# The state's decay inside VectorE's update, the base inverse turned by a DMA transpose, and new orders for all queues

## The chip, the cores and the metric

The kernel runs on one core of one Trainium2 chip. The metric is the device time of one execution in microseconds, the median of the runs. The core has five engines that each work through a list of instructions of their own, in the order in which the program gives them, and wait for each other at semaphores: TensorE (PE, with its weight loads as PEld), VectorE (DVE), ScalarE (ACT), GpSimd (POOL) and SyncE (SP). In this kernel SP does nothing but issue DMAs. The operations of the four computing engines run beside one another.

## The reference

A block of a macaron network: a feed-forward layer, a gated delta-rule attention, and the feed-forward layer again, over x of 8 sequences x 512 tokens x 256 channels, all in float32. What the change touches is the attention, with 16 heads of 128 channels:

```python
def step(St, inp):
    q_, k_, v_, a_, b_ = inp
    sk = jnp.einsum('bhij,bhj->bhi', St, k_)
    err = sk - v_
    Sn = a_[..., None, None] * St - b_[..., None, None] * err[..., None] * k_[..., None, :]
    o_ = jnp.einsum('bhij,bhj->bhi', Sn, q_)
    return (Sn, o_)
```

q, k and v come from x by a projection, a causal convolution of four taps and a silu; a_ (the decay) and b_ (the strength) come from x by two small projections and a sigmoid. The output is normalised for each head, gated, and multiplied by Wo.

## The kernel before, in words

**Tiling.** The recurrence is computed in chunks of C = 128 tokens, so that each sequence has NC = 4 chunks, and for U = 4 heads at a time, so that there are SEQ = 8 x 4 = 32 sequences of four heads and STEPS = 128 tasks t = 0 ... 127; t % 4 is the chunk within the sequence. The tile of a task is 128 partitions x 4 heads x 128, that is 128x512 in the profile. The first feed-forward layer runs ahead (`first_phase`), the last one behind.

**One task.** TensorE makes the Gram product of the keys (`gram_k`), VectorE multiplies it by the decays (`system`, L1843), and GpSimd makes three things of it: the matrix minus the identity in half precision (`system16`, L1318), its part in 2x2 blocks, which is the transposed base of the inverse (`first_inverse`, L1330, tile tt16), and the remainder (`system_low`, L1340). The triangular inverse is then built by doubling in six levels: TensorE (`level_a`, L3683), VectorE's masking (`level`, L1864), TensorE (`level_b`, L3695 and L3697), ScalarE's copy back (`level`, L2841). The levels keep both the inverse (t16) and its transpose (tt16), so level 0 wants the base turned as well: TensorE multiplies tt16 by the identity into PSUM (`first_inverse`, L3670, four matmuls) and ScalarE copies that to t16 (`first_inverse`, L2824). With the inverse come a first solution (L3744, L2858), the check of it (L3754 to L3756), the residual (L1874), the correction (L3766) and the corrected rows w (`corrected`, L1881). ScalarE scales them by the decay to the end of the chunk (`w_decayed`, L2809) and rounds them (`w_high`, L2818), GpSimd makes the low half (`w_low`, L1377), TensorE multiplies by the keys, which a DMA has transposed (`turn_k`, L1148; `update`, L3775 to L3777), and the new state z is that product plus the old state times its decay over the chunk.

**The state.** For the tasks with 0 < t % 4 < 3 (64 of 128) GpSimd computes zs = z * decay (`state`, L1385), with the decay broadcast from the tile cum, and VectorE adds the product out of PSUM (`new_state`, L1891). For t % 4 == 0 VectorE copies the product (L1893), and for t % 4 == 3 there is no new state. `state_k` (L3722) and `read` (L3792) of the next task read z. The scalings of k and q by the same tile cum (`scaled_k`, L1354, and `scaled_q`, L1368) are skipped for t % 4 == 0, and `w_low` and `update` for t % 4 == 3.

**Beside it.** TensorE projects the tasks to come, six matmuls of 512 columns for each of four tiles a step (`project`, L3862, in three parts of two matmuls), ScalarE and VectorE convolve them (`acc` L2732, `tap` L1932) and ScalarE applies the silu (L2742). VectorE makes all decays of a task by one scan (`decays`, L1834) over a tile loaded by `load_decay` (L1127) and the strengths that GpSimd spreads (`strengths`, L1303). The output is normalised (`statistics` L1901, `root` L1392 to L1397, `normed` L2865), turned (L3806), scaled (`affine`, L2875), gated (`gated`, L1424), split (L2884, L1431) and multiplied by Wo (L3829).

**What sets the order.** Nothing at run time: the order of each queue is written out by hand. Each engine has a `step(s)` that lists its operations with their offsets, used for s = 9 ... STEPS - 15; the steps ahead of it and behind it are written out one call at a time. Each operation waits for the semaphores of what it reads and of what it overwrites. There are two buffers for the inverse (tasks t and t + 2 share one, and one PSUM bank), one for cum, z, zs and the decays. SP's queue is in order too: a DMA whose wait is not met holds up all behind it.

## Time and profile before

| | us |
|---|---|
| median of 3 runs | 2328.44 |
| lowest and highest run | 2328.22, 2330.05 |
| the profiled execution, its own time | 2329.14 |
| its span in the trace | 2327.4 |
| granted TensorE clock, mean share of full speed | 0.996 |

The page's shares of busy time are those of the whole span. An engine's busy time is the union of its instructions' times; matmuls are pipelined, so that a matmul of 128 columns is shown with 219 ns while the next one starts 55 ns after it. A "mean ns of one" is therefore not what one more costs. L12 is line 12 of the kernel. In a row of waits, the first name is who waited, the arrow points to what ended the wait.

### The profile page before, as it was taken

What the parts mean: (1) busy time and instruction counts of PE and PEld (TensorE: products, weight loads), DVE (VectorE), ACT (ScalarE), POOL (GpSimd) and SP (SyncE); (2) the same over time, 40 slices, a digit from 0 to 9 for tenths busy, and PEclk for the clock granted to TensorE, in tenths of its full rate; (3) what the DMA queues carried; (4) which work ended last, traced back from release to release, by engine and by line L of the source; (5) the groups of instructions that cost most, each with busy time, mean ns of one, the idle gap of its engine ahead of it and who ended that gap; (6) DMA issues with size and microseconds to landing.
All of it is one profiled execution on the core that took longest, in us unless ns stands there. A gap on an engine that the chain in (4) does not pass through costs nothing.

```text
span 2327.4 us, 66772 instructions
## 1 busy us (share of the span) xinstructions
PE 2209.8 (95%) x25520; PEld 1665.2 (72%) x25520; DVE 2011.9 (86%) x4283; ACT 2042.2 (88%) x4148; POOL 2078.2 (89%) x2159
## 2 busy tenths in 40 slices
PE   4999999999999999999999999999999999999999
PEld 2555677777777777777777777777777777777765
DVE  8888998888988888888888889888898888998644
ACT  3876899999999999999999999999999999899865
POOL 4875799999999999999999999999999999999975
PEclk8999999999999999999999999999999999999999
DMA  5342122222322222212321222212322232222001
GB/s 140 124 148 72 39 52 42 39 48 47 63 62 52 47 47 47 45 36 47 83 46 49 47 48 47 40 41 65 65 57 39 46 68 47 47 38 47 22 28 46
DMA packets 174236, 128.93 MB, mean 55 GB/s; under 512 B 122848, under 2 KB 135136, under 8 KB 173792
## 3 DMA queue, kind: packets, MB, share of 16 engines
q1 hardware_dynamic: 173920, 124.66, 24.0%
q8 instruction: 205, 3.36, 0.6%
q14 instruction: 111, 0.91, 0.1%
HBM read 85.69 MB, written 13.77 MB: 43 GB/s over the span
## 4 chain that ended last, share of the span: by engine, by line
POOL 41%; PE 31%; issue 13%; ACT 9%; DVE 5%; DMA 0%; SPq 0%; POOLq 0%; ACTq 0%; DVEq 0%
PE bank L3862 7%; POOL k_wide L1318 4%; POOL k_narrow L1385 4%; POOL k_wide L1377 4%; POOL k_narrow L1424 4%; PE bank L3931 3%; POOL a_q L1414 3%; POOL k_narrow L1368 3%; POOL a_k L1405 3%; POOL k_narrow L1354 3%; POOL k_solve L1431 3%; POOL a_rstd L1395 3%; POOL k_diag L1303 2%; PE bank L3829 2%; PE bank L831 2%
## 5 line engine op out<-in xcount | busy, mean ns | idle before, releaser
L1932 DVE SCALAR_TENSOR_TENSOR k_rows<-bank,k_prm,k_rows 128x511 f32<-128x511 f32 (+2 forms) x1152 | 850.1, 740 | 10.2 <-ACT k_rows L2732 4.4
L3862 PE MATMUL bank<-k_z,k_kqv 128*128 128x512 f16 x2304 | 634.0, 380 | 5.6 <-DVE k_rows L1932 4.1
L2841 ACT ACTIVATE k_wide<-bank 128x512 f16<-128x512 f32 x640 | 383.6, 600 | 83.0 <-PE bank L3697 82.4
L1864 DVE TENSOR_TENSOR k_y<-bank,k_masks 128x256 f16<-128x256 f32 x768 | 317.6, 414 | 15.0 <-PE bank L3683 14.0
L2732 ACT ACTIVATE k_rows<-bank,k_prm 128x512 f32<-128x512 f32 x384 | 299.0, 779 | 19.4 <-PE bank L3862 19.0
L3697 PE MATMUL bank<-k_wide,k_y 128*128 128x64 f16 x3072 | 271.1, 193 | 0.1
L1424 POOL TENSOR_TENSOR k_narrow<-k_narrow,k_rows 128x512 f32<-128x512 f32 x128 | 204.3, 1596 | 54.2 <-ACT k_narrow L2875 54.0
L3697 PEld LDWEIGHTS bank<-k_wide,k_y 128*128 128x128 f16 x3072 | 206.7, 98 | 43.4 <-DVE k_y L1864 1.5
L3695 PE MATMUL bank<-k_y,k_wide 128*128 128x64 f16 x2560 | 236.1, 193 | 0.9 <-DVE k_y L1864 0.7
L3683 PEld LDWEIGHTS bank<-k_wide 128*128 128x128 f16 x3072 | 169.6, 97 | 90.2 <-ACT k_wide L2841 74.0
L3862 PEld LDWEIGHTS bank<-k_z,k_kqv 128*128 128x128 f16 x2304 | 175.9, 98 | 81.1 <-issue 6.6
L2742 ACT ACTIVATE k_rows<-k_rows 128x512 f32<-128x512 f32 x384 | 228.4, 627 | 0.4 <-DVE k_rows L1932 0.4
L3683 PE MATMUL bank<-k_wide 128*128 128x64 f16 x3072 | 214.7, 193 | 5.0 <-ACT k_wide L2841 2.1
L3695 PEld LDWEIGHTS bank<-k_y,k_wide 128*128 128x128 f16 x2560 | 191.0, 98 | 25.6 <-DVE k_y L1864 8.7
L3862 PE MATMUL bank<-k_z,k_gate 128*128 128x512 f16 x768 | 207.3, 378 | 0.0
L2865 ACT ACTIVATE k_narrow<-bank,a_shift,a_rstd 128x128 f32<-128x128 f32 x512 | 192.8, 463 | 3.5 <-POOL a_shift L1397 1.5
L3829 PE MATMUL bank<-k_wo,k_solve 128*128 128x256 f16 x1536 | 188.5, 272 | 0.2
L3793 PE MATMUL bank<-k_solve,k_wide 128*128 128x128 f32 x1024 | 182.7, 275 | 0.1
L1318 POOL TENSOR_TENSOR k_wide<-k_solve,k_ident 128x512 f16<-128x512 f32 x128 | 163.2, 1275 | 7.9 <-DVE k_solve L1843 7.7
L1834 DVE TENSOR_TENSOR_SCAN a_prod<-a_decay,k_diag 128x516 f32<-128x516 f32 x128 | 161.8, 1264 | 0.3
L1405 POOL TENSOR_TENSOR a_k<-k_rows,a_k 128x512 f16<-128x512 f32 x128 | 149.7, 1170 | 10.6 <-ACT a_k L2778 10.6
L1330 POOL TENSOR_TENSOR k_wide<-k_wide,k_mask0t 128x512 f16<-128x512 f16 x128 | 149.2, 1166 | 9.6
(176 smaller groups left out, 6863.8 us busy)
## 6 DMA issues: line engine op xcount, KB each, us to landing
a_decay<-decay_rows SPq DMA_DIRECT2D x128, 258.0 KB, 4.1
k_solve<-cumulative_rows SPq DMA_DIRECT2D x96, 258.0 KB, 3.7
weight_pairs<-k_wide SPq DMA_DIRECT2D x15, 512.0 KB, 3.0
k_kqv<-weight_pairs SPq DMA_DIRECT2D x9, 512.0 KB, 4.5
stream<-in_L_attn_x SPq DMA_DIRECT2D x8, 512.0 KB, 7.7
out<-stream SPq DMA_DIRECT2D x7, 512.0 KB, 2.9
k_rows<-in_L_attn_Wk SPq DMA_DIRECT2D x4, 512.0 KB, 4.6
k_rows<-in_L_attn_Wq SPq DMA_DIRECT2D x4, 512.0 KB, 5.2
```

The lines of the kernel that those rows point to most:

```text
L1318: nc.gpsimd.tensor_tensor(am16[:, par], at[:, :, :], all_units(ident[:, :]), ALU.subtract).then_inc(m["pool_am"], 1)
L1424: nc.gpsimd.tensor_tensor(oa[:, :, :], oa[:, :, :], gb[:, n % 2, :, c * C:(c + 1) * C], ALU.mult).then_inc(m["pool_og"], 1)
L1864: nc.vector.tensor_tensor(even(y16[:, j], mb), bank[LEV[par]][:, 0:U * C // 2].rearrange("p (u b m) -> p u b m", u=U, m=mb), masks[:, j].r ...
L1932: nc.vector.scalar_tensor_tensor(out=dst[:, d:S], in0=bank[PJ[j % 2]][:, 0:S - d], scalar=prm[:, i, U * (n // B) + u, TAPS - 1 - d:TAPS - ...
L2732: nc.scalar.activation((kb, qb, vb)[i][:, n % 2, u], bank[PJ[j % 2]][:, :], ACT.Identity, bias=prm[:, i, h, TAPS:], scale=prm[:, i, h, TAP ...
L2742: nc.scalar.activation(dst, dst, ACT.Silu).then_inc(m[f"act_silu{j}"], 1)
L2841: nc.scalar.activation(both, bank[LEV[par]][:, :].rearrange("p (two b m) -> p two b m", two=2, m=mb), ACT.Copy).then_inc(m[f"act_lev{par}" ...
L3683: mm = pe.matmul(at_half(LEV[par], 0, u), am16[:, par, u], halves(t16[par][:, u], mb, 0), start=True, stop=True)
L3695: pe.matmul(at_half(LEV[par], 0, u), tt16[par][:, u], halves(y16[:, j, u], mb, 0), start=True, stop=True)
L3697: mm = pe.matmul(at_half(LEV[par], half, u), y16[:, j, u], halves(tt16[par][:, u], mb, 1), start=True, stop=True)
L3829: mm = pe.matmul(bank[SUM][:, 0:H], o[:, u], wo16[:, wh, u], start=(u == 0 and wh == 0 and o is oh), stop=(u == U - 1 and wh == 1))
L3862: mm = pe.matmul(bank[PJ[j % 2]][:, :], wt, z16[:, zh, k, cols], start=(x == 0), stop=(x == 5))
```

## The change

What it does: (1) `state` is gone from GpSimd, with its tile zs. VectorE's `new_state` now computes z = z * last + product in place, by four `scalar_tensor_tensor` of 128 columns, one for each head, with the decay as a scalar of each partition; a new ScalarE operation, `state_ends`, copies these four scalars out of cum into a small tile. (2) The base inverse is turned by a DMA transpose on SP's queue (`turn_base`), from tt16 straight to t16; TensorE's and ScalarE's `first_inverse` are gone, and `level_a(t, 0)` waits for the DMA. (3) The orders of all six lists are other ones, in `step` and in the calls written out ahead of it and behind it. On GpSimd `query_low` moves from the end of the step to the place between `system16` and `first_inverse`, `scaled_k` from the first half to the end of the step before (of task s - 1 in place of s - 2), `strengths` to s in place of s + 1. The core of the diff, without the calls that are written out:

```diff
@@ -1005,8 +1005,8 @@
     mix = wide[:, 2].rearrange("p (a u c) -> p a u c", a=2, u=U)
     wd = wide[:, 3, 0:U * C].rearrange("p (u c) -> p u c", u=U)
     w2 = wide[:, 3, U * C:].bitcast(F16).rearrange("p (w u c) -> p w u c", w=2, u=U)
-    kt16 = sb("kt16", [P, KR, 2, U, C], F16); ends = sb("ends", [P, 2, U])
-    kg, qg, z, zs, on, oa = (narrow[:, i].rearrange("p (u c) -> p u c", u=U) for i in range(6))
+    kt16 = sb("kt16", [P, KR, 2, U, C], F16); ends = sb("ends", [P, 2, U]); last = sb("last", [P, 2, U])
+    kg, qg, z, on, oa = (narrow[:, i].rearrange("p (u c) -> p u c", u=U) for i in (0, 1, 2, 4, 5))
     at, wv = (solve[:, i * U * C:(i + 1) * U * C].rearrange("p (u c) -> p u c", u=U) for i in range(2))
     rhs16, res16, oh, ol = (solve[:, (2 * U + i * U // 2) * C:(2 * U + (i + 1) * U // 2) * C].bitcast(F16)
                             .rearrange("p (u c) -> p u c", u=U) for i in range(4))
@@ -1016,12 +1016,12 @@
     rstd = sb("rstd", [P, U]); shift = sb("shift", [P, U]); nmean = sb("nmean", [P, U])
 
     names = dict(
-        dma="decay cum pairs kt",
-        pe="gram0 gram1 l0 y0 y1 t0 t1 vt kz w0 aw corr ot o upd wo pj0 pj1 pj2 pj3",
+        dma="decay cum pairs kt base0 base1",
+        pe="gram0 gram1 y0 y1 t0 t1 vt kz w0 aw corr ot o upd wo pj0 pj1 pj2 pj3",
         dve="scan at mix y0 y1 res w z mv out " + " ".join(f"{k}{j}" for k in ("tap", "conv") for j in range(PER)),
-        act="rhs16 w16 ends wd t0 lev0 lev1 on oa oh kh qh gate one "
+        act="rhs16 w16 ends last wd lev0 lev1 on oa oh kh qh gate one "
             + " ".join(f"{k}{j}" for k in ("acc", "silu") for j in range(PER)),
-        pool="diag am tt al kg qg zs kl ql var og ol wl",
+        pool="diag am tt al kg qg kl ql var og ol wl",
     )
     m = {f"{e}_{n}": sem(f"{e}_{n}") for e, v in names.items() for n in v.split()}
     a_rows, g_rows, w_saved, w_pairs = scratch
...
@@ -1134,7 +1134,7 @@
                 sp.wait_ge(ready["down"], MT * B)
             need(sp, m["pool_kg"], nz(t))
             need(sp, m["pool_qg"], nz(t))
-            need(sp, m["pool_zs"], nzs(t))
+            need(sp, m["act_last"], nzs(t))
             sp.dma_start(cum[:, :, :].rearrange("p u x -> p (u x)"), g_rows[t:t + 1].broadcast_to([P, U * CX]))\
                 .then_inc(m["dma_cum"], 16)
 
...
@@ -1147,6 +1147,16 @@
             need(sp, m["pe_upd"], nk(t) - KR + 1)
             sp.dma_start(kt16[:, nk(t) % KR].rearrange("p w u c -> p (w u) c"),
                          k16[:, :, :, :].rearrange("p w u c -> p (w u c)"), transpose=True).then_inc(m["dma_kt"], 16)
+
+        def turn_base(t):
+
+            if not known(t):
+                return
+            par = t % 2
+            sp.wait_ge(m["pool_tt"], t + 1)
+            need(sp, m[f"pe_y{par}"], NL * (t // 2))
+            sp.dma_start(t16[par], tt16[par].rearrange("p u c -> p (u c)"), transpose=True)\
+                .then_inc(m[f"dma_base{par}"], 16)
 
         def load_pairs(s):
 
@@ -1170,9 +1180,10 @@
             sp.dma_start(pair_tiles(kit, x), w_pairs[x]).then_inc(m["dma_pairs"], 16)
 
         def step(s):
+            load_cum(s + 1)
             turn_k(s + 2)
-            load_cum(s + 1)
             load_decay(s + 3)
+            turn_base(s + 2)
             load_pairs(s)
             load_last(s)
 
...
@@ -1376,15 +1410,6 @@
             need(pool, m["pe_upd"], nk(t))
             nc.gpsimd.tensor_tensor(w2[:, 1], wd[:, :, :], w2[:, 0], ALU.subtract).then_inc(m["pool_wl"], 1)
 
-        def state(t):
-
-            if not known(t) or not 0 < t % NC < NC - 1:
-                return
-            pool.wait_ge(m["dma_cum"], 16 * (nz(t) + 1))
-            pool.wait_ge(m["dve_z"], nk(t))
-            nc.gpsimd.tensor_tensor(zs[:, :, :], z[:, :, :], bc(cum[:, :, C], D),
-                                    ALU.mult).then_inc(m["pool_zs"], 1)
-
         def root(t):
             if not known(t):
                 return
@@ -1433,18 +1458,17 @@
 
         def step(s):
             system16(s - 1)
+            query_low(s - 1)
             first_inverse(s - 1)
             w_low(s - 3)
-            scaled_k(s - 2)
             low(s - 4)
             root(s - 3)
-            system_low(s - 1)
             scaled_q(s - 2)
             key_low(s)
-            state(s - 2)
+            system_low(s - 1)
+            strengths(s)
             gated(s - 3)
-            strengths(s + 1)
-            query_low(s)
+            scaled_k(s - 1)
 
         def root2(e):
 
...
@@ -1885,10 +1898,15 @@
                 return
             dve.wait_ge(m["pe_upd"], nk(t) + 1)
             if t % NC:
-                dve.wait_ge(m["pool_zs"], nzs(t) + 1)
+                dve.wait_ge(m["act_last"], nzs(t) + 1)
+                dve.wait_ge(m["dve_z"], nk(t))
                 if edge(t):
                     dve.wait_ge(m["pe_o"], t + 1)
-                nc.vector.tensor_tensor(z[:, :, :], zs[:, :, :], units(SUM), ALU.add).then_inc(m["dve_z"], 1)
+                for u in range(U):
+                    ins = nc.vector.scalar_tensor_tensor(
+                        out=z[:, u], in0=z[:, u], scalar=last[:, nzs(t) % 2, u:u + 1],
+                        in1=bank[SUM][:, u * D:(u + 1) * D], op0=ALU.mult, op1=ALU.add)
+                ins.then_inc(m["dve_z"], 1)
             else:
                 nc.vector.tensor_copy(z[:, :, :], units(SUM)).then_inc(m["dve_z"], 1)
 
@@ -1936,29 +1954,29 @@
                 .then_inc(m[f"dve_tap{j}"] if d < TAPS - 1 else m[f"dve_conv{j}"], 1)
 
         def step(s):
+            system(s - 1)
             residual(s - 3)
             level(s - 2, 2)
-            system(s - 1)
             corrected(s - 3)
             tap(s + 2, 0, 1)
             level(s - 2, 3)
             tap(s + 2, 0, 2)
             tap(s + 2, 0, 3)
             statistics(s - 3)
+            level(s - 2, 4)
+            aggregated(s - 3)
             tap(s + 2, 1, 1)
-            aggregated(s - 3)
             new_state(s - 3)
+            mixing(s - 1)
             tap(s + 2, 1, 2)
-            level(s - 2, 4)
+            level(s - 1, 0)
             tap(s + 2, 1, 3)
-            mixing(s - 1)
-            level(s - 1, 0)
+            level(s - 2, 5)
             tap(s + 2, 2, 1)
-            level(s - 2, 5)
+            output(s - 4)
             tap(s + 2, 2, 2)
-            output(s - 4)
+            level(s - 1, 1)
             tap(s + 2, 2, 3)
-            level(s - 1, 1)
             decays(s)
 
         def stats2(e):
...
@@ -2796,6 +2814,15 @@
             nc.scalar.activation(ends[:, nk(t) % 2], prod[:, :].rearrange("p (u x) -> p u x", u=U)[:, :, C], ACT.Copy)\
                 .then_inc(m["act_ends"], 1)
 
+        def state_ends(t):
+
+            if not known(t) or not 0 < t % NC < NC - 1:
+                return
+            act.wait_ge(m["dma_cum"], 16 * (nz(t) + 1))
+            if known(t - NC):
+                act.wait_ge(m["dve_z"], nk(t - NC) + 1)
+            nc.scalar.activation(last[:, nzs(t) % 2], cum[:, :, C], ACT.Copy).then_inc(m["act_last"], 1)
+
         def w_decayed(t):
 
             if not known(t) or t % NC == NC - 1:
@@ -2817,12 +2844,6 @@
             need(act, m["pe_upd"], nk(t))
             nc.scalar.activation(w2[:, 0], wd[:, :, :], ACT.Copy).then_inc(m["act_wd"], 1)
 
-        def first_inverse(t):
-            if not known(t):
-                return
-            act.wait_ge(m["pe_l0"], t + 1)
-            nc.scalar.activation(t16[t % 2], units(LEV[t % 2]), ACT.Copy).then_inc(m["act_t0"], 1)
-
         half = U * C // 2
 
         def level(t, j):
@@ -2884,31 +2905,31 @@
             nc.scalar.activation(oh[:, :, :], oa[:, :, :], ACT.Copy).then_inc(m["act_oh"], 1)
 
         def step(s):
+            level(s - 1, 0)
+            level(s - 2, 5)
+            right_side(s - 2)
             affine(s - 3)
+            row_ends(s - 1)
+            one(s + 1)
             first_solution(s - 2)
+            level(s - 1, 1)
             silu(s + 2, 1)
-            level(s - 1, 1)
+            gate(s + 2)
             query_high(s)
-            gate(s + 2)
             acc(s + 3, 0)
             level(s - 1, 2)
             w_decayed(s - 2)
             w_high(s - 2)
+            level(s - 1, 3)
             high(s - 3)
             acc(s + 3, 1)
-            one(s + 2)
-            level(s - 1, 3)
-            silu(s + 3, 0)
             silu(s + 2, 2)
             key_high(s + 1)
-            first_inverse(s)
+            silu(s + 3, 0)
+            level(s - 1, 4)
+            state_ends(s - 1)
             acc(s + 3, 2)
-            level(s - 1, 4)
             normed(s - 2)
-            level(s, 0)
-            right_side(s - 1)
-            level(s - 1, 5)
-            row_ends(s)
 
         def z_normed(e):
 
...
@@ -3656,27 +3666,18 @@
                 mm = pair_products(units(TURN)[:, u], k16, q16, u)
             mm.then_inc(m["pe_gram1"], 1)
 
-        def first_inverse(t):
+        def level_a(t, j):
+
             if not known(t):
                 return
-            par = t % 2
-            pe.wait_ge(m["pool_tt"], t + 1)
-            if t == 0:
+            par, mb = t % 2, LEVELS[j]
+            if t == 0 and j == 0:
                 pe.wait_ge(ready["hidden"], MT * B)
-            if t == 1:
+            if t == 1 and j == 0:
                 pe.wait_ge(ready["scaled"], KT * B)
-            need(pe, m[f"act_lev{par}"], NL * (t // 2))
-            for u in range(U):
-                mm = pe.matmul(units(LEV[par])[:, u], tt16[par][:, u], ident16[:, :], start=True, stop=True)
-            mm.then_inc(m["pe_l0"], 1)
-
-        def level_a(t, j):
-
-            if not known(t):
-                return
-            par, mb = t % 2, LEVELS[j]
             if j == 0:
-                pe.wait_ge(m["act_t0"], t + 1)
+                pe.wait_ge(m[f"dma_base{par}"], 16 * (t // 2 + 1))
+                need(pe, m[f"act_lev{par}"], NL * (t // 2))
             else:
                 pe.wait_ge(m[f"act_lev{par}"], NL * (t // 2) + j)
             for u in range(U):
@@ -3864,43 +3865,42 @@
                 mm.then_inc(m[f"pe_pj{j}"], 1)
 
         def step(s):
-            level_b(s - 1, 0)
-            project(s + 2, 3, 0)
-            project(s + 2, 3, 1)
-            level_b(s - 2, 5)
-            out_turned(s - 3)
-            level_a(s - 1, 1)
-            project(s + 2, 3, 2)
-            first_solution(s - 2)
+            gram_k(s)
             project(s + 3, 0, 0)
-            level_b(s - 1, 1)
+            check_solution(s - 2)
+            level_a(s - 1, 2)
             project(s + 3, 0, 1)
-            check_solution(s - 2)
             project(s + 3, 0, 2)
-            level_a(s - 1, 2)
-            gram_k(s)
+            project(s + 3, 1, 0)
             correction(s - 2)
             level_b(s - 1, 2)
-            project(s + 3, 1, 0)
             project(s + 3, 1, 1)
+            project(s + 3, 1, 2)
             level_a(s - 1, 3)
-            project(s + 3, 1, 2)
             read(s - 2, 0, U // 2)
+            level_b(s - 1, 3)
             read(s - 2, U // 2, U)
-            level_b(s - 1, 3)
             gram_q(s)
+            level_a(s - 1, 4)
             project(s + 3, 2, 0)
             project(s + 3, 2, 1)
             update(s - 2)
-            first_inverse(s)
-            level_a(s - 1, 4)
+            level_b(s - 1, 4)
+            v_turned(s - 1)
             project(s + 3, 2, 2)
-            v_turned(s - 1)
-            state_k(s - 1)
-            level_b(s - 1, 4)
             level_a(s, 0)
             output(s - 3)
             level_a(s - 1, 5)
+            state_k(s - 1)
+            level_b(s, 0)
+            project(s + 3, 3, 0)
+            level_b(s - 1, 5)
+            out_turned(s - 2)
+            level_a(s, 1)
+            project(s + 3, 3, 1)
+            project(s + 3, 3, 2)
+            first_solution(s - 1)
+            level_b(s, 1)
```

## Rows read from the trace of the kernel before

**Rows 1.** The page: span, and busy time of each engine.

```profile
span 2327.4 us, 66772 instructions
...
PE 2209.8 (95%) x25520; PEld 1665.2 (72%) x25520; DVE 2011.9 (86%) x4283; ACT 2042.2 (88%) x4148; POOL 2078.2 (89%) x2159
```

**Rows 2.** Four steps: stretch, length, busy PE, PEld, DVE, ACT, POOL; clock, DMA.

```profile
1207.15:1222.35 15.20, 14.34 (x187) 11.18 (x186) 12.91 (x29) 14.04 (x29) 14.72 (x17) 1.00 0.21 45
1222.35:1236.15 13.80, 13.69 (x173) 10.54 (x172) 13.20 (x30) 12.59 (x27) 11.43 (x13) 1.00 0.22 56
1236.15:1252.38 16.23, 15.71 (x198) 12.34 (x196) 14.84 (x33) 15.54 (x35) 15.99 (x17) 1.00 0.23 62
1252.38:1268.60 16.22, 15.36 (x195) 12.18 (x194) 13.91 (x31) 14.78 (x31) 15.98 (x18) 1.00 0.23 52
```

**Rows 3.** Waits from 400 to 2000 us: total, times, longest.

```profile
DVE k_narrow L1891 <- PE bank L3777: 81.6, 52, 1.6
PE bank L3775 <- POOL k_wide L1377: 57.2, 76, 0.9
POOL k_narrow L1424 <- ACT k_narrow L2875: 49.7, 52, 1.7
```

**Rows 4.** Timeline of GpSimd and of VectorE's scan: start, length, line.

```profile
1201.77 1.22 DVE L1834 TENSOR_TENSOR_SCAN a_prod<-a_decay,k_diag 128x516 f32<-128x516 f32 x1
...
1201.81 2.02 POOL L1385 TENSOR_TENSOR k_narrow<-k_narrow,k_solve 128x512 f32<-128x512 f32 x1
1203.80 1.27 POOL L1424 TENSOR_TENSOR k_narrow<-k_narrow,k_rows 128x512 f32<-128x512 f32 x1
...
1217.98 1.22 DVE L1834 TENSOR_TENSOR_SCAN a_prod<-a_decay,k_diag 128x516 f32<-128x516 f32 x1
...
1218.33 1.94 POOL L1424 TENSOR_TENSOR k_narrow<-k_narrow,k_rows 128x512 f32<-128x512 f32 x1 [0.24 <-ACT k_narrow L2875]
```

**Rows 5.** Line L1385, `state`, from 400 to 2000 us: its lengths.

```profile
L1385 POOL TENSOR_TENSOR k_narrow<-k_narrow,k_solve x52: 1051/2011/2027, 402.8 to 1981.7; 128x512 f32<-128x512 f32 x52
```

**Rows 6.** The groups of operations that price the parts, 400 to 2000 us.

```profile
L1891 DVE TENSOR_TENSOR k_narrow<-k_narrow,bank 128x512 f32<-128x512 f32 x52 | 35.7, 687 | 81.6 <-PE bank L3777 81.6
L1917 DVE SCALAR_TENSOR_TENSOR stream<-bank,stream 128x256 f32<-128x256 f32 x105 | 43.4, 413 | 0.0
L2824 ACT ACTIVATE k_wide<-bank 128x512 f16<-128x512 f32 x104 | 61.5, 591 | 16.7 <-PE bank L3670 16.7
L2796 ACT ACTIVATE a_ends<-a_prod 128x4 f32<-128x4 f32 x78 | 20.0, 256 | 0.0
```

**Rows 7.** Timeline around one update, base turn and first level, three engines.

```profile
1208.50 1.16 POOL L1330 TENSOR_TENSOR k_wide<-k_wide,k_mask0t 128x512 f16<-128x512 f16 x1
1209.62 1.16 POOL L1377 TENSOR_TENSOR k_wide<-k_wide 128x512 f16<-128x512 f32 x1
...
1207.31 0.63 ACT L2818 ACTIVATE k_wide<-k_wide 128x512 f16<-128x512 f32 x1
...
1210.92 0.22 PE L3775 MATMUL bank<-k_wide,a_kt 128*128 128x128 f16 x1 [0.86 <-POOL k_wide L1377]
...
1211.59 0.39 PE L3670 MATMUL bank<-k_ident,k_wide 128*128 128x128 f16 x4
1211.81 0.28 PE L3683 MATMUL bank<-k_wide 128*128 128x64 f16 x4
...
1213.92 0.28 PE L3683 MATMUL bank<-k_wide 128*128 128x64 f16 x4
```

**Rows 8.** The DMA transpose of the keys (L1148): issue, then landing.

```profile
L1148 SPq DMA_TRANSPOSE a_kt<-a_k x96: 1231/1233/2351, 219.1 to 2162.6; - x96
...
DMA to landing us min/median/max: 3.0/3.1/6.6
```

**Rows 9.** Loads on the same queue, the page: issues, KB each, us to landing.

```profile
a_decay<-decay_rows SPq DMA_DIRECT2D x128, 258.0 KB, 4.1
k_solve<-cumulative_rows SPq DMA_DIRECT2D x96, 258.0 KB, 3.7
```

More of the change, by code:

```diff
@@ L1596, in _ @@
         w_low(5)
-        scaled_k(6)
         low(4)
         root(5)
+        scaled_q(6)
+        system_low(7)
+        strengths(8)
         key_low(8)
-        system_low(7)
-        state(6)
-        scaled_q(6)
         gated(5)
-        strengths(9)
-        query_low(8)
+        scaled_k(7)
         for s in range(9, STEPS - 14):
             step(s)
-        low(STEPS - 18)
         system16(STEPS - 15)
         first_inverse(STEPS - 15)
+        query_low(STEPS - 15)
+        strengths(STEPS - 14)
@@ L1638, in _ @@
         scaled_q(STEPS - 14)
-        state(STEPS - 14)
         system_low(STEPS - 13)
-        strengths(STEPS - 11)
         gated(STEPS - 15)
-        query_low(STEPS - 12)
         system16(STEPS - 12)
         first_inverse(STEPS - 12)
+        query_low(STEPS - 12)
+        scaled_k(STEPS - 13)
+        w_low(STEPS - 14)
         low(STEPS - 15)
-        w_low(STEPS - 14)
-        scaled_k(STEPS - 13)
         root(STEPS - 14)
+        system_low(STEPS - 12)
+        key_low(STEPS - 11)
@@ L1650, in _ @@
+        strengths(STEPS - 11)
         scaled_q(STEPS - 13)
-        key_low(STEPS - 11)
+        gated(STEPS - 14)
         query_low(STEPS - 11)
-        system_low(STEPS - 12)
-        strengths(STEPS - 10)
-        gated(STEPS - 14)
         system16(STEPS - 11)
         first_inverse(STEPS - 11)
+        system_low(STEPS - 11)
+        low(STEPS - 14)
         root(STEPS - 13)
-        low(STEPS - 14)
-        system_low(STEPS - 11)
+        key_low(STEPS - 10)
+        scaled_k(STEPS - 11)
@@ L1675, in _ @@
         query_low(STEPS - 9)
-        gated(STEPS - 12)
+        system16(STEPS - 9)
+        first_inverse(STEPS - 9)
         low(STEPS - 12)
-        state(STEPS - 11)
-        system16(STEPS - 9)
-        strengths(STEPS - 8)
-        first_inverse(STEPS - 9)
         w_low(STEPS - 11)
@@ L1695, in _ @@
         w_low(STEPS - 10)
-        strengths(STEPS - 7)
+        root(STEPS - 10)
+        low(STEPS - 11)
+        key_low(STEPS - 7)
         system_low(STEPS - 8)
-        root(STEPS - 10)
+        scaled_q(STEPS - 9)
+        strengths(STEPS - 6)
         query_low(STEPS - 7)
-        key_low(STEPS - 7)
-        scaled_q(STEPS - 9)
         gated(STEPS - 10)
@@ L3323, in _ @@
-        first_solution(STEPS - 12)
+        level(STEPS - 12, 3)
+        one(STEPS - 9)
+        key_high(STEPS - 10)
+        level(STEPS - 12, 4)
+        right_side(STEPS - 12)
+        acc(STEPS - 8, 2)
+        normed(STEPS - 13)
+        level(STEPS - 12, 5)
+        level(STEPS - 11, 0)
+        state_ends(STEPS - 11)
+        first_solution(STEPS - 12)
+        affine(STEPS - 13)
+        level(STEPS - 11, 1)
+        query_high(STEPS - 10)
         silu(STEPS - 8, 0)
         gate(STEPS - 8)
+        acc(STEPS - 7, 0)
```

2410 lines of the change are left out of this document (1189 added, 1221 removed).

## The prediction

> **What bounds the kernel now.** The shares of the whole span [rows 1] name TensorE, 95%, but with the other three at 86 to 89% they settle nothing: in a software pipeline the question is which list is full in which step. So I went on to the views in this order. First the length of a step: from 400 to 2000 us 104 tasks pass (L2824 runs 104 times there [rows 6]), 15.38 us each. The timeline of GpSimd shows that they are not alike but repeat in fours, because the operations that skip a chunk skip it by t % 4. One such group, cut at `system16`, takes 15.20 + 13.80 + 16.23 + 16.22 = 61.45 us [rows 2]. In the two long steps GpSimd is busy for 15.99 of 16.23 and 15.98 of 16.22 us and the rest is spread over the gaps between instructions: it never waits. These two are the steps with `state`. In the third step, 15.20 us, it waits 0.24 us [rows 4], in the fourth, 13.80 us, it is idle for 2.4 us, and TensorE is busy for 13.69 of 13.80.
>
> Then the waits: TensorE stands before `update` until `w_low` is done, 76 times, 57.2 us in the 26 groups of that stretch, so 2.2 us in each; VectorE stands before `new_state` because `update` is late, 81.6 us [rows 3]. What makes `w_low` late is not its input: the rounding that it reads ends at 1207.31 + 0.63 = 1207.94, and `w_low` starts at 1209.62 [rows 7]. It stands behind `system16` and `first_inverse` in GpSimd's list. So GpSimd's full list sets two steps of four and, by `w_low`, costs TensorE 0.5 to 0.9 us in three; the rest is TensorE's own work, 14.34 + 13.69 + 15.71 + 15.36 = 59.10 us in a group [rows 2].
>
> **Part 1, `state` leaves GpSimd.** It is shown with 2.01 us [rows 5], but that isn't what it costs. At 1201.81 it takes 2.02 us while VectorE's scan runs (1201.77, 1.22 us), and `gated` behind it 1.27; where there is no `state`, the next scan (1217.98) falls on `gated`, which then takes 1.94 [rows 4]. The shortest `state` is 1.051 us [rows 5]. Whatever GpSimd runs under the scan is some 0.7 to 0.95 us longer; that stretch stays and moves to the neighbour, and 1.05 us is what goes. That is 64 x 1.05 = 67 us of GpSimd's time, 2.10 in a group, where a sum with the shown length would have 64 x 2.01 = 129 us. The page "SBUF — State Buffer" of the Trainium skill (section "SBUF: two separate sides") gives a rule for it: VectorE and GpSimd share a pair of ports, and a VectorE operation with two SBUF inputs, as this scan is, locks out a GpSimd operation that reads SBUF. By that rule, the trace agrees, the stretch moves to the neighbour.
>
> The four new VectorE operations read z from SBUF and the product from PSUM, as the taps do, under which GpSimd's operations keep their length. Their price: the nearest row is 128x256 of the same kind, 0.413 us [rows 6]. Four of 128 columns lie between 4 x 0.413 / 2 = 0.83 less the overlap of neighbours, say 0.6, and 4 x 0.413 = 1.65 us, in place of 0.687. I take 0.95, a quarter microsecond more in two steps of four; between the ends it is nearer to the low one since half the columns are half the work. VectorE's busiest step goes from 14.84 to 15.1 [rows 2]; a part of that lies in the 1.6 us that it waits before `new_state` today. `state_ends` is a copy of four columns, 0.256 us as `row_ends` is [rows 6], in ScalarE's list ahead of an `acc` and `normed`; it is paid by what part 2 takes off. What waits for it is the next load of cum on SP. SP's order is now cum, k's transpose, decay, base; if `state_ends` came late, all four would.
>
> **Part 2, the base is turned by a DMA.** TensorE loses four matmuls a task. The next operation starts 0.22 us after the first of them (1211.59 and 1211.81 [rows 7]), 0.88 us in a group. ScalarE loses 0.591 us a task and the wait ahead of it, 16.7 us in all [rows 6], which is a gain on an engine that has idle time already. SP issues 128 more DMAs. An issue occupies SP for 1.23 us and lands 3.1 us after it began, for the keys' transpose, of twice the size [rows 8]; SP has the room. Is the 3.1 us hidden? Today `first_inverse` on GpSimd is done at 1209.66, and `level_a(t, 0)` starts at 1213.92 [rows 7]: 4.26 us, most of it other TensorE work. The landing needs 3.1 and a semaphore, 3.3 us. But `query_low`, 1.16 us like its neighbours, now stands between `system16` and `first_inverse`, and GpSimd is a microsecond further ahead: 4.26 - 1.16 + 1.05 = 4.15 against 3.3. Hidden, with 0.85 us to spare, which a landing like the decays' 4.1 [rows 9] would use up. This is bounded by a gain of nothing and the 6.6 us of the longest landing, 2.5 us a task.
>
> The page "VectorE: DVE Perf Modes" of the Trainium skill (section "The three transpose paths") speaks against this part: it has 390 ns for a 128x128 block on TensorE and 1309 ns by the DMA crossbar, and advises TensorE. By its figure four blocks would take an estimated 5.2 us one after the other. The trace disagrees: eight blocks land in 3.1 us [rows 8].
>
> **Part 3, the orders.** The move that counts is `scaled_k`, which skips t % 4 == 0: a step earlier, it now leaves its gap in the 15.20 us step, where GpSimd was nearly full (some 1.1 us less there), and fills the 13.80 us step, where it had 2.4 us idle. It also needs cum a step earlier. The load can go when `scaled_q` of the task before is done; behind `scaled_q` stand `key_low`, `system_low`, `strengths` and `gated`, three of some 1.1 us [rows 7] and one of 1.27 to 1.94 [rows 4], 4.6 us or more, against a landing of 3.7 [rows 9]. Hidden. `scaled_k` and all the others keep their lengths and counts.
>
> **The sum**, for a group of four steps. TensorE's stall before `update`, 2.2 us, goes: each is at most 0.9 us and `w_low` comes 1.05 us earlier. In its place the next to come late is TensorE's own list. The base turn: -0.88. VectorE's longer update and a late base here and there: +0.2. That is -2.9, to 58.55 us, in which TensorE would be busy for 59.10 - 0.88 = 58.2 and GpSimd for 58.13 - 2.1 = 56.0, so both fit. There are 26 groups from 400 to 2000 us, -75 us. The other 24 tasks run in the ramps, where other work stands beside them, and I give these six groups 1 us each, -6. Together -81. The profiled execution's own 2329.1 becomes 2248; that lies 0.7 us above the median of the runs, which makes no difference.
>
> **The rivals.**
> (1) Better than that, -4 us a group: TensorE's 59.10 holds pipeline tails (four matmuls are shown with 0.39 us and cost 0.22 [rows 7]), so its true floor is some 0.9 lower, and the new orders may reach it: -104 - 6 = 2219. Against it: four lists, all busy for over 93% of 58.55 us then, rarely mesh that well.
> (2) GpSimd's gain is half lost: once it is ahead, it waits for others, as `gated` does today for ScalarE, 49.7 us [rows 3], or as `w_low` would for its rounding. Then half of the 67 us is left and nothing else: 2295.
> (3) The slow one: the base lands late. SP's queue is in order, and the transpose shares the DMA engines with two 258 KB loads. If it lands after 5.35 us, halfway between 4.1 and 6.6 [rows 8, 9], TensorE stands 5.5 - 4.15 = 1.35 us before each `level_a(t, 0)`, which eats the 0.73 us a task of gain and 0.6 more: 104 x 0.6 = 62 us, 2391. It turns into a loss from a landing of 4.7 us on. For it: the landing of a base isn't in the trace. Against: 96 transposes with a median of 3.1.
> (4) No change: GpSimd's list isn't the bound but only full, and the recurrence (`state_k` through to `new_state`) takes as long as the step. Against it, 1.7 us between the end of the rounding and `w_low` [rows 7], which is slack inside that loop.
>
> **How the numbers follow.** The forecast 2248 has 0.55, (1) 0.10, (2) 0.20, (3) 0.11, (4) 0.04. The range reaches from (1) with a little more in the ramps, 2214, up over (2) to 2318; (3) and the worst of (4) stay outside. A measurement of this kernel can tell 0.2%, 5 us, from no change: faster 0.85, the same 0.04, slower 0.11.
>
> **What the profile would show.** Right: steps of about 15.2, 14.2, 13.6 and 15.2 us; no wait of L3775 for L1377 above 10 us; `gated` at 2.0 us in all tasks, since the scan always falls on it or on one neighbour, and GpSimd's busy time near 2078 - 67 = 2011 us, not 1950; the base landing in 3.1 us or less with no wait of `level_a` for it; VectorE's four operations at 0.25 us each and no GpSimd operation longer under them. Wrong: a new wait of TensorE at L3683 for the DMA (rival 3), GpSimd idle more than 3 us in a group with TensorE still waiting (rival 2), or a granted clock below 1.00 in the steady part, which today is at the full 2.4 GHz [rows 2].

## The result, and the profile after

The changed kernel takes 2349.8 us (median of 4 runs, 2347.2 to 2352.1) against 2328.6 us for the kernel before: a ratio of 1.009, 95% interval 1.0072 to 1.0107. The profiled execution has a span of 2347.1 us against 2327.4. So the change costs 21 us, where 81 us less were forecast. The page of the changed kernel, its busy times, to be read beside [rows 1]:

```profile
span 2347.1 us, 66128 instructions
...
PE 2230.3 (95%) x25008; PEld 1646.3 (70%) x25008; DVE 2116.4 (90%) x4475; ACT 1980.7 (84%) x4084; POOL 2000.5 (85%) x2095
```

GpSimd has lost 78 us, where 67 were forecast, and ScalarE 62. But VectorE is busy for 105 us more. The same group of four steps as in [rows 2], again cut at `system16` (columns as there):

```profile
1258.76:1275.16 16.40, 15.85 (x196) 12.53 (x197) 15.15 (x35) 14.44 (x31) 15.06 (x16) 1.00 0.29 70
1275.16:1290.47 15.31, 15.25 (x186) 11.74 (x183) 14.46 (x32) 14.03 (x31) 12.93 (x16) 1.00 0.15 32
1290.47:1305.24 14.77, 14.10 (x168) 10.39 (x168) 14.17 (x30) 12.31 (x26) 12.78 (x13) 1.00 0.24 64
1305.24:1320.69 15.45, 14.87 (x180) 11.11 (x180) 14.88 (x31) 14.14 (x32) 15.03 (x16) 1.00 0.18 46
```

The group takes 61.93 us, 0.5 more than before. GpSimd is now idle for 6.1 us in it (61.93 - 55.79), and VectorE (third busy number) has gone from 54.86 to 58.65. The granted clock is 1.00 in all four. Where VectorE's 3.8 us come from, the operations by shape show, 400 to 2000 us of the changed kernel (busy us, mean ns | idle before):

```profile
L1847 DVE TENSOR_TENSOR_SCAN a_prod<-a_decay,k_diag 128x516 f32<-128x516 f32 x104 | 195.4, 1879 | 9.2 <-ACT a_ends L2814 8.3 <-POOL k_diag L1337 0.8
L1906 DVE SCALAR_TENSOR_TENSOR k_narrow<-k_narrow,a_last,bank 128x128 f32<-128x128 f32 x204 | 57.3, 343 | 9.4 <-PE bank L3778 9.4
L1449 POOL TENSOR_TENSOR k_narrow<-k_narrow,k_rows 128x512 f32<-128x512 f32 x103 | 158.1, 1535 | 42.9 <-ACT k_narrow L2896 42.6
L1388 POOL TENSOR_TENSOR k_narrow<-k_rows,k_solve 128x512 f32<-128x512 f32 x77 | 137.2, 1782 | 0.0
```

The scan, 1.22 us in [rows 4], now has a mean of 1.88 us: 0.66 us more in each task, 2.6 in a group. `gated` (L1449) got shorter, and `scaled_k` (L1388) went from 1.18 to 1.78 us. Both in the kernel before, in the same stretch:

```profile
L1424 POOL TENSOR_TENSOR k_narrow<-k_narrow,k_rows 128x512 f32<-128x512 f32 x104 | 169.7, 1632 | 49.7 <-ACT k_narrow L2875 49.7
L1354 POOL TENSOR_TENSOR k_narrow<-k_rows,k_solve 128x512 f32<-128x512 f32 x78 | 92.2, 1182 | 0.0
```

The timeline of four engines shows how, in three steps of the changed kernel:

```profile
1271.76 1.22 DVE L1847 TENSOR_TENSOR_SCAN a_prod<-a_decay,k_diag 128x516 f32<-128x516 f32 x1
...
1271.79 2.27 POOL L1449 TENSOR_TENSOR k_narrow<-k_narrow,k_rows 128x512 f32<-128x512 f32 x1 [0.93 <-ACT k_narrow L2896]
...
1286.38 0.78 ACT L2896 ACTIVATE k_narrow<-bank,k_lnb,k_lnwn 128x512 f32<-128x512 f32 x1
1287.05 0.22 ACT L2814 ACTIVATE a_ends<-a_prod 128x4 f32<-128x4 f32 x1
...
1287.25 1.27 POOL L1449 TENSOR_TENSOR k_narrow<-k_narrow,k_rows 128x512 f32<-128x512 f32 x1 [0.27 <-ACT k_narrow L2896]
...
1287.46 2.14 DVE L1847 TENSOR_TENSOR_SCAN a_prod<-a_decay,k_diag 128x516 f32<-128x516 f32 x1 [0.16 <-ACT a_ends L2814]
...
1290.31 0.68 DVE L1887 TENSOR_TENSOR k_solve<-bank,k_solve 128x512 f16<-128x512 f32 x1
1290.47 1.27 POOL L1352 TENSOR_TENSOR k_wide<-k_solve,k_ident 128x512 f16<-128x512 f32 x1 [1.95 <-DVE k_solve L1856]
...
1291.04 0.40 PE L3767 MATMUL bank<-k_solve,k_wide 128*128 128x128 f16 x4 [0.58 <-DVE k_solve L1887]
...
1302.28 2.02 DVE L1847 TENSOR_TENSOR_SCAN a_prod<-a_decay,k_diag 128x516 f32<-128x516 f32 x1
...
1303.17 2.11 POOL L1388 TENSOR_TENSOR k_narrow<-k_rows,k_solve 128x512 f32<-128x512 f32 x1
```

At 1271.76 the scan starts 0.03 us ahead of `gated`: the scan keeps its 1.22 us and `gated` takes 2.27. At 1287.25 `gated` starts 0.21 us ahead of the scan: `gated` keeps its 1.27 us and the scan takes 2.14, and then GpSimd itself waits 1.95 us for VectorE, which is late. Whoever comes first keeps its length, and the other one pays. The price can be paid twice: at 1303.17 `scaled_k`, behind a `gated` that had won, starts under the stretched scan and takes 2.11 us. From 400 to 2000 us of the changed kernel `gated` starts first in 77 of 104 tasks, by 0.2 us at the median, and these 77 scans are all longer than 1.4 us; in the kernel before it never starts first. The page "SBUF — State Buffer" of the Trainium skill (section "SBUF: two separate sides") has this as a rule: the one of the two that starts first has the port pair for its whole instruction. The trace agrees in both directions on who pays; the second loses 1.00 us in the first case and 0.92 in the other, a little less than the 1.19 and 1.06 us for which the first still runs.

What decides the race stands in the two ACT rows. ScalarE's list has `affine(s - 3)`, which releases `gated`, and right behind it `row_ends(s - 1)`, which frees the tile that the scan overwrites. In the orders of before `row_ends` stood at the end of the step and nothing held the scan.

How the scan's stretch can become time stands in the rows L1887 and L3767. VectorE's residual stands two places behind the scan, and TensorE's `correction` needs it:

```profile
PEld bank L3767 <- DVE k_solve L1887: 83.0, 77, 1.4
PE bank L3767 <- DVE k_solve L1887: 45.2, 77, 1.0
```

These waits occur 77 times from 400 to 2000 us. In the kernel before, TensorE's waits for the residual come to 0.5 us in the same stretch. The wait before `update`, 57.2 us there [rows 3], is gone.

### The profile page after: what moved, and what is told of

Its sections match the earlier page's. It is cut to its first block and busy times, and to the rows that moved or that the text cites. A ratio compares the mean times of both kernels' runs of the same rounds, so it can differ in the third digit from the quotient of the medians.

```text
span 2347.1 us, 66128 instructions
## 1 busy us (share of the span) xinstructions
PE 2230.3 (95%) x25008; PEld 1646.3 (70%) x25008; DVE 2116.4 (90%) x4475; ACT 1980.7 (84%) x4084; POOL 2000.5 (85%) x2095
## 5 line engine op out<-in xcount | busy, mean ns | idle before, releaser
L3863 PE MATMUL bank<-k_z,k_kqv 128*128 128x512 f16 x2304 | 603.2, 380 | 4.4 <-DVE k_rows L1950 4.2
L3863 PEld LDWEIGHTS bank<-k_z,k_kqv 128*128 128x128 f16 x2304 | 189.5, 98 | 135.2 <-ACT k_rows L2776 27.1
L1847 DVE TENSOR_TENSOR_SCAN a_prod<-a_decay,k_diag 128x516 f32<-128x516 f32 x128 | 235.3, 1838 | 11.0 <-ACT a_ends L2814 8.6
L1449 POOL TENSOR_TENSOR k_narrow<-k_narrow,k_rows 128x512 f32<-128x512 f32 x128 | 193.7, 1513 | 58.0 <-ACT k_narrow L2896 56.0
L2760 ACT ACTIVATE k_rows<-k_rows 128x512 f32<-128x512 f32 x384 | 242.8, 637 | 0.2 <-DVE k_rows L1950 0.2
L3794 PE MATMUL bank<-k_solve,k_wide 128*128 128x128 f32 x1024 | 191.3, 280 | 0.0
L1456 POOL TENSOR_TENSOR k_solve<-k_narrow,k_solve 128x512 f16<-128x512 f32 x128 | 148.9, 1164 | 32.0 <-ACT k_solve L2905 32.0
L1388 POOL TENSOR_TENSOR k_narrow<-k_rows,k_solve 128x512 f32<-128x512 f32 x96 | 163.5, 1703 | 2.2 <-DMA k_solve<-cumulative_rows 2.1
```

The source lines that it names most:

```text
L1847: nc.vector.tensor_tensor_scan(prod[:, :], decay[:, :], diag[:, :, :].rearrange("p u x -> p (u x)"), 0.0, ALU.mult, ALU.add).then_inc(m["d ...
L2760: nc.scalar.activation(dst, dst, ACT.Silu).then_inc(m[f"act_silu{j}"], 1)
L3794: mm = pe.matmul(units(OUT)[:, u], mix[:, t % 2, u], wv[:, u], start=not c, stop=True)
L3863: mm = pe.matmul(bank[PJ[j % 2]][:, :], wt, z16[:, zh, k, cols], start=(x == 0), stop=(x == 5))
```

## The experiments

All times are medians, each beside the kernel before, whose median was 2328.2 to 2328.6 us in every set.

**The parts alone, in the orders of before.** Part 1 is the diff of the change for `state`, `new_state` and `state_ends`, with

```diff
             level(s - 1, 4)
+            state_ends(s - 1)
```

in ScalarE's list. Part 2 turns the base by DMA for tasks 11 to 113, with `turn_base(s + 2)` behind `load_decay(s + 3)` on SP.

> The kernel before, its orders unchanged, with only the state's decay moved from GpSimd into VectorE's update (state_ends behind level(t, 4) on ScalarE). Theory A (the new orders put GpSimd's gated ahead of VectorE's scan, so that the shared port holds up the scan): with the old orders the scan keeps its 1.22 us, GpSimd loses 1.05 us in two steps of four, and the time is 2265 to 2300 us. Rival B (VectorE's longer update, 1.12 us in place of 0.69, makes VectorE's list the bound whatever the order): 2330 to 2345 us, the scan at 1.22 us all the same.

> The kernel before, its orders unchanged, with the base inverse of tasks 11 to 113 turned by the DMA transpose and nothing on TensorE and ScalarE for them. Theory A: GpSimd's list still bounds two steps of four, so little comes of it: 2310 to 2330 us. Rival C (the base lands late, TensorE waits for it at the first level): above 2335 us, with a wait of level_a for the DMA of more than 0.2 us a task.

> Both parts of the change (the base by DMA for tasks 11 to 113) in the orders of the kernel before. Theory A, the loss sits in the new orders alone: 2250 to 2300 us, the scan at 1.22 us. Rivals B and C, the loss sits in the parts: 2335 us or more.

Measured: part 1 alone 2296.2 us (ratio 0.986, 0.9846 to 0.9875), part 2 alone 2328.0 us (0.9998, 0.9989 to 1.0007), both 2296.4 us (0.9863, 0.9848 to 0.9878). So the parts together give 32 us, all of it from part 1, and the new orders cost 53 us: the loss sits there. (The changed kernel also turns the 25 bases outside tasks 11 to 113 by DMA; but the steady group alone is 1.77 us longer than the 60.16 us below, some 46 us in 26 groups.) Theory A holds for where the loss is; rivals B and C fall. Part 1 alone, the scan and `gated` from 400 to 2000 us, then one group of four steps:

```profile
L1415 POOL TENSOR_TENSOR k_narrow<-k_narrow,k_rows 128x512 f32<-128x512 f32 x107 | 217.5, 2032 | 73.6 <-ACT k_narrow L2867 73.6
...
L1812 DVE TENSOR_TENSOR_SCAN a_prod<-a_decay,k_diag 128x516 f32<-128x516 f32 x107 | 131.4, 1228 | 0.2
```

```profile
1202.66:1262.82 60.16, 59.32 (x742) 46.29 (x741) 55.64 (x126) 56.66 (x121) 55.95 (x58) 1.00 0.24 54
```

The scan comes first in all tasks but one of 107 (1.228 us) and `gated` pays (2.03 us). GpSimd's work in the group is 55.95 us, yet the group takes 60.16: `gated` now waits for ScalarE in every task, 73.6 us in place of 49.7 [rows 3].

**Who starts first.** Four kernels made from the changed one by edits of its steady step alone. The first makes `gated` wait for the end of the scan, the second for VectorE's last tap, which stands right ahead of the scan:

```diff
+            pool.wait_ge(m["dve_scan"], t + 4)      # first kernel, in gated(t)
+            pool.wait_ge(m["dve_conv2"], t + 6)     # second kernel, in gated(t)
```

> The changed kernel, in whose steady step gated also waits until the scan that runs beside it is done, so that GpSimd cannot hold the shared port when the scan starts. Theory A: the scan goes from 1.88 to 1.22 us, VectorE's list becomes 2.6 us shorter in a group of four steps, and the time is 2285 to 2320 us. Rival B (it is the update, not the scan): the scan gets shorter, but the time stays within 8 us of 2350, since GpSimd gets 1.2 us of waiting a step in return.

> The changed kernel, in whose steady step gated also waits for VectorE's last tap of the step, the operation right ahead of the scan. So gated can't start before the scan, but does not wait for its end. If it is the start that decides who gets the port: the scan is back at 1.22 us, gated at 2.0 to 2.3, scaled_k at 1.18, and the time lies 15 to 40 us below 2350 and below the 2330 of the kernel in which gated waits for the scan's end. If the scan's length isn't what costs the time: within 8 us of 2350.

The third adds no wait and no work. It exchanges two neighbours on ScalarE; a fourth kernel has this exchange and the wait for the tap:

```diff
             right_side(s - 2)
-            affine(s - 3)
             row_ends(s - 1)
+            affine(s - 3)
```

> The changed kernel with two neighbours of ScalarE's steady step exchanged: row_ends(s - 1), which releases VectorE's scan, ahead of affine(s - 3), which releases GpSimd's gated. If gated wins the port only because its release comes 0.2 us before the scan's: the scan is back near 1.22 us in most steps and the time is 2310 to 2335 us. If VectorE comes later than both releases anyway: scan above 1.7 us, time within 8 us of 2350.

> Both edits together (gated behind the last tap, row_ends ahead of affine). By the port theory they do the same thing, so they don't add: within 8 us of the better one of the two.

Measured: waiting for the scan's end 2329.6 us, for the tap 2358.0, the exchange 2313.4, exchange and tap 2305.9. The scans of these four, in that order, 400 to 2000 us:

```profile
L1849 DVE TENSOR_TENSOR_SCAN a_prod<-a_decay,k_diag 128x516 f32<-128x516 f32 x105 | 130.8, 1245 | 8.9 <-POOL k_diag L1337 4.5 <-ACT a_ends L2816 4.1
```

```profile
L1849 DVE TENSOR_TENSOR_SCAN a_prod<-a_decay,k_diag 128x516 f32<-128x516 f32 x103 | 184.2, 1788 | 8.9 <-POOL k_diag L1337 4.4 <-ACT a_ends L2816 3.9
```

```profile
L1847 DVE TENSOR_TENSOR_SCAN a_prod<-a_decay,k_diag 128x516 f32<-128x516 f32 x106 | 155.8, 1470 | 0.7 <-POOL k_diag L1337 0.5
```

```profile
L1849 DVE TENSOR_TENSOR_SCAN a_prod<-a_decay,k_diag 128x516 f32<-128x516 f32 x106 | 132.0, 1246 | 2.9
```

Beside each other, from 400 to 2000 us; the last column is how long TensorE's matmuls waited for the residual before `correction`:

| kernel | us | scan, mean us | `gated` started first | wait for the residual, us |
|---|---|---|---|---|
| changed | 2349.8 | 1.88 | 77 of 104 | 45.2 |
| `gated` behind the scan's end | 2329.6 | 1.25 | 0 of 105 | 0.2 |
| `gated` behind the tap | 2358.0 | 1.79 | 49 of 103 | 40.3 |
| exchange | 2313.4 | 1.47 | 28 of 106 | 17.0 |
| exchange and tap | 2305.9 | 1.25 | 1 of 106 | 0.2 |

One exchange of two neighbours is worth 36 us. The scan goes from 1.88 to 1.47 us with it, short of the 1.22 expected, and the wait for the residual from 45.2 to 17.0 us. With the tap on top the scan is at 1.25 us and 44 of the 53 us are back. The first kernel's scan is just as short, but its `gated` stands for the whole scan, 139.7 us of waiting, and so it gets only 20. It lies 10 us above the range expected for it: the scan's length isn't all, the time of `gated` counts too. The second, by itself, missed and is the most telling. Its timeline has a step in which both are released almost at once, the scan by the end of `strengths` (L1337), the operation ahead of `gated` on GpSimd, and the scan comes 0.04 us late:

```profile
1262.92 1.27 POOL L1451 TENSOR_TENSOR k_narrow<-k_narrow,k_rows 128x512 f32<-128x512 f32 x1
...
1262.96 2.33 DVE L1849 TENSOR_TENSOR_SCAN a_prod<-a_decay,k_diag 128x516 f32<-128x516 f32 x1 [0.17 <-POOL k_diag L1337]
```

So `gated` was held for the tap and the scan was held for something else right after it: both prices at once.

**The race turned round in the old orders.** Part 1 in the old orders, with one wait more for the scan:

```diff
             dve.wait_ge(m["dma_decay"], 16 * (t + 1))
+            dve.wait_ge(m["act_w16"], t - 1)
```

> The old orders with the state's decay on VectorE (2296 us), and one wait more: in the steady part VectorE's scan also waits for first_solution of task s - 2 on ScalarE, which comes right behind the affine that releases gated. So the order of the two releases is turned round in the other direction, in lists that had the scan first. By the port theory the scan goes from 1.23 to 1.9 to 2.1 us, gated from 2.03 to 1.3, and the time rises by 20 to 45 us, to 2316 to 2341. If the order of the releases costs nothing by itself and the changed kernel was slow for some other reason: 2296 to 2306 us.

Measured: 2357.9 us, 62 above its base, more than expected. The scan and `gated`:

```profile
L1814 DVE TENSOR_TENSOR_SCAN a_prod<-a_decay,k_diag 128x516 f32<-128x516 f32 x103 | 175.1, 1700 | 83.8 <-issue 83.8
L1415 POOL TENSOR_TENSOR k_narrow<-k_narrow,k_rows 128x512 f32<-128x512 f32 x103 | 132.2, 1283 | 84.7 <-ACT k_narrow L2869 84.7
```

The lengths change places, 1.70 and 1.28 us, in lists that were fast; `gated` starts first in 102 of 103 tasks, and TensorE's matmuls wait 43.2 us for the residual, where the base has no such wait. But the added wait alone holds VectorE for 0.8 us a task (83.8 us of idle), so the 62 us can't be put down to the port alone. The exchange on ScalarE is the clean one of the two.

**What is left between 2306 and 2296 us.** The fourth kernel above with the gate later on ScalarE:

```diff
-            gate(s + 2)
             query_high(s)
             acc(s + 3, 0)
+            gate(s + 2)
```

> The changed kernel with both edits (2306 us), and gate(s + 2) two places later in ScalarE's steady step. There ScalarE waits 19 us in gate for gated, and TensorE 39 + 14 us for gate. If these waits are what still parts it from 2296: 2292 to 2301 us. If the gate only moves the wait (TensorE's bank is free later): 2303 to 2312 us.

Measured: 2446.1 us, far outside both expectations. TensorE, which needs the bank that `gate` frees, waits for it 173.9 us with its weight loads and 132.1 with its matmuls. The 10 us stay unexplained.

**Why part 2 gives nothing.** With both parts in the old orders TensorE waits in `state_k` for VectorE's new state, 17.0 us. With part 1 alone that wait is 0.5 us. The base turn had stood between `update` and `state_k`; it took 0.22 us a task, 23 us in 104 tasks, and most of that comes back as this wait. Three attempts to use the time: `state_k` one place later, `state_k` waiting head by head, and the latter with `w_low` ahead of `first_inverse` on GpSimd.

```diff
+            level_b(s - 1, 4)          # first kernel
             state_k(s - 1)
-            level_b(s - 1, 4)
+                    pe.wait_ge(m["dve_zu"], (U - 1) * (nzs(t) - 1) + u + 1)   # second and third
+            w_low(s - 3)               # third
             first_inverse(s - 1)
-            w_low(s - 3)
```

> Both parts of the change in the orders of before, with state_k(s - 1) behind level_b(s - 1, 4) on TensorE in the steady step. In the run without this, TensorE waited 17 us in state_k for VectorE's new state, where the base turn had been the cover. If that wait is what ate part 2's 0.22 us a task: that wait goes under 5 us and the time falls from 2296 to 2280 to 2291 us. If TensorE's own list isn't the limit there: within 4 us of 2296.

> Both parts in the old orders (2296 us), with state_k waiting for the new state head by head in place of all four. It tells whether part 2 gave nothing because TensorE, 0.22 us earlier, only waited for VectorE's longer update (17 us in state_k): then that wait is gone and the time falls by 8 to 20 us, to 2276 to 2288. If not: within 4 us of 2296.

> As the run before it, with w_low(s - 3) ahead of first_inverse(s - 1) on GpSimd. TensorE's wait before update (41 us in the run with both parts) should go, and the base lands 1.16 us later, of which some 0.2 to 1 us shows as a wait of the first level for the DMA. If the first counts for more: 5 to 15 us below the run before it; if the second: 5 to 40 us above it.

Measured: 2365.1, 2295.1 and 2318.3 us. What TensorE waits for in the first of them:

```profile
PE bank L3733 <- DVE k_y L1861: 82.4, 77, 1.2
```

and in the second:

```profile
PE bank L3733 <- DVE k_y L1861: 17.1, 52, 0.3
```

L3733 is `level_b`, and L1861 VectorE's masking. In the first kernel `state_k` had been the cover of level 4's masking, which costs 69 us once it is gone. In the second the 17.0 us of `state_k` are gone and 17.1 us stand at `level_b`. The wait has moved by one operation; both hang on VectorE's list behind the same late update. The time is the same within 4 us, as the second branch had it. In the third, the base is 1.2 us later, but the first level waits for the DMA in only 9 tasks, 9.5 us, and GpSimd waits 42.2 us for the rounding. Its 23 us lie in the range of the second branch, yet the wait named there doesn't account for them.

So I tried to take level 4 out of the way, as the new orders do: `level_a` of it ahead of `update` on TensorE, its masking ahead of `new_state` on VectorE; with both parts, with part 1 alone, and with the finer wait.

```diff
+            level_a(s - 1, 4)
             update(s - 2)
-            level_a(s - 1, 4)
...
+            level(s - 2, 4)
             new_state(s - 3)
             tap(s + 2, 1, 2)
-            level(s - 2, 4)
```

> Both parts in the old orders (2296 us), with two places taken from the new orders: level_a(s - 1, 4) ahead of update on TensorE, and VectorE's level(s - 2, 4) ahead of new_state. If part 2 gave nothing because level_b of level 4 hangs on VectorE's list behind the late update, both stalls are filled: 2278 to 2290 us. If GpSimd's 0.7 us of waiting before gated is what holds the step: 2293 to 2299 us.

> The same two moves with the base still turned by TensorE (2296 us without them). If the time is now TensorE's own list, it lies 4 to 20 us above the run with the DMA transpose, and that is what part 2 is worth: 2286 to 2300 us. If part 2 is worth nothing here either: within 3 us of that run.

> The first of these three, with state_k waiting for the state head by head. If state_k's wait for the new state is what is left once level 4 is out of the way: 5 to 12 us below it. If not: within 4 us of it.

Measured: 2337.3, 2333.0 and 2341.3 us, some 37 to 46 us above their bases. The first two lie outside both of their expectations; the third is 4.0 us above the first, at the edge of its second one. In the first, ScalarE's copy of level 4 stands for up to 1.46 us with `normed` behind it. I take this to delay `affine`, and so `gated`; no run isolates it:

```profile
1215.58 0.60 ACT L2852 ACTIVATE k_wide<-bank 128x512 f16<-128x512 f32 x1 [1.46 <-PE bank L3735]
1216.07 1.15 ACT L2876 ACTIVATE k_narrow<-bank,a_shift,a_rstd 128x128 f32<-128x128 f32 x3
```

`gated` then waits 105.1 us where it waited 73.1 in the run with both parts, and the scan is at 1.45 us: the port race has come back. `gated` starts first in 23 of 104 tasks there, in 25 of 104 in the second kernel (scan 1.43 us) and in 75 of 104 in the third (scan 2.00 us). Still the third is only 4 us slower than the first. So the number of lost races does not give the time by itself; it matters what waits behind the scan, and in the third TensorE's matmuls wait 13.4 us for the residual, against 45.2 in the changed kernel. Part 2 is worth nothing here either; with it the time is 4 us longer (2337.3 against 2333.0).

## Why the prediction was wrong, point by point

**The step that failed and turned the sign** is in part 1, "that stretch stays and moves to the neighbour", with part 3's "`scaled_k` and all the others keep their lengths and counts". It took the stretch at the shared port as a cost of GpSimd, on whichever operation. It is a cost of whoever comes second. The rule quoted there from the Trainium skill was read one way only, with VectorE as the one that locks out; it holds for either engine, as said with the result. In the rows of before the scan always came first, so it never showed on VectorE. The new orders put `gated` 0.2 us ahead of the scan in 77 of 104 tasks, and the 0.8 to 0.9 us went to VectorE's list, by then the fullest but TensorE's. None of the four rivals had this: the slow one put its loss into the landing of the base. The exchange on ScalarE gives back 36 us and with the wait for the tap 44; the sum counted on the new orders, and they cost 53.

**The stall before `update`**, 2.2 us a group, was to go entirely, and in the changed kernel it did. But "in its place the next to come late is TensorE's own list" failed: the next to come late was VectorE's residual, for which the matmuls of `correction` wait 45.2 us and their weight loads 83.0. In the old orders, with GpSimd's 2.1 us gone, the group fell by 1.3 us, from 61.45 to 60.16. GpSimd's own work came out as forecast, 55.95 us against 56.0, but being ahead it waits for ScalarE before `gated`, in every task, and stands idle for 4.2 us a group. That is the sign that rival (2) named. Its 2295 us against 2296 for part 1 alone is in part luck: it took half of the gain without a working, and for a kernel in the new orders.

**The base turn**, -0.88 us a group, was worth 0 in the old orders, without part 1 (2328.0 against 2328.3) and with it (2296.4 against 2296.2). With part 1, what TensorE no longer does it waits, since the stretch between `update` and `level_b` of level 4 is held by VectorE. Without part 1 the wait that ate it was not isolated. Work taken off TensorE was counted as time.

**VectorE's longer update** was mis-sized: 0.25 us more was taken, and the timelines show 1.12 us for the four against 0.69, 0.43 more. One of 128 columns takes 0.343 us, well above half of the 0.413 us of 256 columns [rows 6], so "half the columns are half the work" failed.

**What held.** `state` was worth 1.05 us and not 2.01: with part 1 alone GpSimd's busy time falls from 2078.2 to 2008.0 us (2011 forecast), and `gated` stands at a mean of 2.03 us. The transposes of the base land in 2.4 us, against 3.3 allowed, and in the changed kernel TensorE waits for one 3 times in the steady part, 1.9 us in all. The figure by which the page "VectorE: DVE Perf Modes" of the Trainium skill (section "The three transpose paths") spoke against part 2 gave an estimated 5.2 us for four blocks; 2.4 us were measured. The advice there was put too simply: by the same page (section "Rules for kernel authors") TensorE is the choice if PSUM will do as the destination and the DMA crossbar otherwise, and this tile goes to SBUF. The cum tile was in time one step earlier: from 400 to 2000 us `scaled_k` never waited for it.

## What to carry to other kernels

Where VectorE and GpSimd meet at the shared port, look at which of the two starts first and what releases each: two neighbours in a third engine's list may decide who pays, and a fully loaded engine must not be the one. Time taken off one engine of a pipeline that is full on four counts only up to the next wait; before counting it, write down who is released by the shortened operation and what stands there. A local move that fills one stall often takes away another's cover or turns the race round again (here, against the kernel each was made from: 69, 41, 37, 46, 140 and 23 us lost, and 36 won by one alone), so test such a move by itself and keep the one that wins: the fastest here are part 1 in the old orders (2296.2 us) and both parts with the head-by-head wait (2295.1 us), which can't be told apart.

## What the runs showed of the hardware

The order of the starts decides the port for the whole instruction. Counted over ten of these kernels, from 400 to 2000 us: wherever `gated` and the scan started within 0.15 us of each other, exactly one of the two was stretched, and with a lead of 0.06 us or more that was always the second. Below that the shown starts don't settle it: a lead of 0.04 us was enough for `gated` at 1262.92, but in the kernel with part 1 alone and level 4 moved it led by 0.04 or 0.05 us in 25 tasks and paid all the same in 6 of them, as here:

```profile
679.82 2.32 POOL L1415 TENSOR_TENSOR k_narrow<-k_narrow,k_rows 128x512 f32<-128x512 f32 x1 [1.66 <-ACT k_narrow L2867]
...
679.86 1.22 DVE L1812 TENSOR_TENSOR_SCAN a_prod<-a_decay,k_diag 128x516 f32<-128x516 f32 x1
```

A transpose of 128x512 in half precision lands in 2.4 us at the median and occupies SP for 1.19 us, one of twice the size in 3.1 and 1.23 [rows 8]: most of it isn't size. The four updates, 0.343 us each, end after 1.12 us, so they overlap by some 18% of their summed 1.37 us.

What stays open: the last 10 us between the repaired new orders (2305.9) and the old ones (2296.4), and which wait holds the old ones at 60.16 us a group, now that finer waits and earlier levels only moved it.
